# Per-head sums of squares of K: one ScalarE pass and a VectorE reduction become eight ScalarE passes with an accumulator

**Profiler page.** How to read it: one execution, slowest core, us unless ns; L and a number is a source line. 1 busy time by engine, 2 the same in 40 slices (tenths; PEclk the granted TensorE clock), 3 DMA queues, 4 the chain that set the end, 5 groups by cost and what they waited for, 6 DMA issues and landing times.

```text
span 10934.7 us, 103401 instructions; the slowest of 8 cores (10916.3 to 10934.7 us)
## 1 busy us (share of the span) xinstructions
PE 5837.5 (53%) x29554; PEld 2738.8 (25%) x29865; DVE 4851.3 (44%) x16593; ACT 2673.6 (24%) x4510; POOL 137.6 (1%) x272
## 2 busy tenths in 40 slices
PE   3344545533444454343545543445455588777788
PEld 1122222212222222122222221122222233333333
DVE  4555545555555455555554545555555111111111
ACT  2222222222222222222222222222222122221121
POOL 0000000000000000000000000000000100000000
PEclk5555555555555555555555555555555799999999
DMA  0000000000000000000000000000000501111100
GB/s 18 20 3 18 2 18 2 13 8 18 20 1 3 18 3 18 20 1 20 2 19 1 3 18 20 2 18 3 16 1 1 106 27 31 39 39 39 39 28 33
DMA packets 67319, 192.32 MB, mean 18 GB/s; under 512 B 9192, under 2 KB 9232, under 8 KB 66768
## 3 DMA queue, kind: packets, MB, share of 16 engines
q0 software_dynamic: 36864, 83.90, 3.9%
q1 hardware_dynamic: 29904, 101.79, 2.8%
HBM read 168.89 MB, written 67.11 MB: 22 GB/s over the span
## 4 chain that ended last, share of the span: by engine, by line
PE 40%; DVE 35%; issue 13%; ACT 7%; DMA 2%; another core or an unknown queue 2%; DVEq 1%; POOL 0%; ACTq 0%; SPq 0%; POOLq 0%
DVE S_sb L736 8%; DVE PT L822 7%; PE ps_c L838 7%; PE pt_x L812 5%; PE pt_y L812 5%; PE ps_b L1097 4%; PE ps_a L1097 4%; PE ps_c L1074 4%; PE ps_d L1074 4%; DVE mcol L753 2%; DVE qn_tok L591 2%; DVE kst L617 2%; DVE S_sb L746 2%; DVE qst L520 2%; ACT P_B L783 2%
## 5 line engine op out<-in xcount | busy, mean ns | idle before, releaser
L783 ACT ACTIVATE P_A<-S_sb,negm,rstdq_win 128x256 bf16<-128x256 f32 (+15 forms) x512 | 661.5, 1292 | 3602.1 <-PE pt_y L812 2569.8
L838 PE MATMUL ps_c<-PT,vst 128*64 128x512 bf16 (+3 forms) x2560 | 734.4, 556 | 1189.1 <-DVE PT L822 1189.1
L723 PE MATMUL ps_s<-kst,qst 128*128 128x512 bf16 (+2 forms) x1265 | 649.2, 530 | 585.0 <-DVE S_sb L736 430.0
L822 DVE COPY PT<-pt_y 128x1024 bf16<-128x1024 bf16 (+2 forms) x640 | 374.2, 585 | 1089.9 <-PE pt_y L812 1089.9
L822 DVE COPY PT<-pt_x 128x1024 bf16<-128x1024 bf16 (+1 forms) x640 | 407.8, 637 | 1012.7 <-PE pt_x L812 1012.3
L736 DVE TENSOR_SCALAR_CACHE_REDUCE S_sb<-ps_s 128x512 f32<-128x512 f32 (+2 forms) x1152 | 673.7, 614 | 321.9 <-remote 196.2
L783 ACT ACTIVATE P_B<-S_sb,negm,rstdq_win 128x256 bf16<-128x256 f32 (+15 forms) x512 | 661.3, 1292 | 525.0 <-DVE negm L766 524.4
L812 PE MATMUL pt_x<-id_bf,P_A 128*128 128x128 bf16 x2304 | 358.6, 305 | 696.4 <-ACT P_B L783 675.5
L1109 DVE TENSOR_SCALAR ybf<-ps_a,b2col 128x512 bf16<-128x512 f32 x64 | 48.1, 751 | 1354.1 <-PE ps_a L1097 1354.1
L605 PE MATMUL pt_y<-id_bf,qn_tok 128*64 128x128 bf16 x1024 | 132.1, 310 | 883.5 <-DVE qn_tok L591 883.5
L838 PEld LDWEIGHTS ps_c<-PT,vst 128*64 128x64 bf16 x2560 | 204.9, 128 | 1492.7 <-issue 1492.7
(11 more groups left out here) (189 smaller groups left out, 8595.4 us busy)
## 6 DMA issues: line engine op xcount, KB each, us to landing
x_buf<-x SPq DMA_DIRECT2D x64, 512.0 KB, 7.0
x2s<-x_buf POOLq DMA_DIRECT2D x64, 512.0 KB, 6.2
x_buf<-x2s SPq DMA_DIRECT2D x64, 512.0 KB, 7.3
y<-x_buf SPq DMA_DIRECT2D x64, 512.0 KB, 4.3
xln<-x POOLq DMA_DIRECT2D x64, 256.0 KB, 3.8
xln<-x2s POOLq DMA_DIRECT2D x64, 256.0 KB, 5.2
w1b<-W POOLq DMA_DIRECT2D x32, 256.0 KB, 8.8
w2b<-W POOLq DMA_DIRECT2D x32, 256.0 KB, 8.4
```

The lines of the kernel that those rows point to most:

```text
L723: P.step("pe", lambda t, h=h, qt=qt, off=off, w=w, ps=ps: t.matmul(ps[:, 0:w], qstack[h][:, qt * 128:(qt + 1) * 128], kstack[h][:, off:off ...
L783: P.step("ac", lambda a, P_sb=P_sb, po0=po0, klen=klen, slot=slot, spar=spar, rc=rc: a.activation(out=P_sb[:, po0:po0 + klen], in_=S2[spar ...
L822: P.step("dv", lambda v, par=par, qt_min=qt_min: v.tensor_copy(PT2[par][:].rearrange("p (h f) -> p h f", f=512) [:, :, qt_min * 128:512], ...
L838: P.step("pe", lambda t, hi=hi, grp=grp, v0=v0, par=par, qt_min=qt_min, j=j, nj=nj: t.matmul(ps_c[hi * HD:(hi + 1) * HD, qt_min * 128:512] ...
```

**Starting point.**

| what | value |
|---|---|
| median of 3 runs | 10936.27 us |
| profiled execution, own time | 10936.49 us |
| its span, slowest core | 10934.7 us |
| busy: TensorE, VectorE, ScalarE | 5837.5, 4851.3, 2673.6 us |
| one unit of q, k and v late in the trace, start to start of k's square | 11.88 us |
| busy in 12 us of that stretch: VectorE, ScalarE | 6.91, 3.07 us |
| granted TensorE clock in that stretch | 0.50 |
| k's reduction by VectorE | 128 times, median 686 ns |
| k's square by ScalarE | 128 times, median 577 ns in three of its four tiles |

**Task.**

```python
def _rms_norm(x, w):
    ms = jnp.mean(jnp.square(x), axis=-1, keepdims=True)
    return x * jax.lax.rsqrt(ms + EPS) * w
q_c_norm = _rms_norm(q_c, q_norm_w)
...
k_c, v_c = (kv[..., :HD], kv[..., HD:])      # HD = 64
k_c_norm = _rms_norm(k_c, k_norm_w)
k_r = jnp.einsum('bhtd,rd->bhtr', xh, W_KR)
...
scores = jnp.einsum('bhqd,bhkd->bhqk', q, k) * scale
```

**Patch.** Only the k branch is touched. The square of the 128x512 block becomes eight squares of 128x64, each with `accum_out` into one column of `msq`. The reduction by VectorE and the two handovers around it are gone; the logarithm waits for ScalarE alone. The q branch keeps its square and its reduction.

```diff
-                        P.step("ac", lambda a, ps=ps: a.activation(
-                            out=sqp_bf[:], in_=ps[:, 0:GW],
-                            func=AF.Square),
-                            wait=[(pe_pr, mm_done)] + r_sqp.waits(),
-                            inc=ac_pr)
+                        for hh in range(HHALF):
+                            P.step("ac", lambda a, hh=hh, ps=ps: a.activation(
+                                out=sqp_bf[:, hh * HD:(hh + 1) * HD],
+                                in_=ps[:, hh * HD:(hh + 1) * HD],
+                                func=AF.Square,
+                                accum_out=msq[:, hh:hh + 1]),
+                                wait=([(pe_pr, mm_done)] + r_sqp.waits()
+                                      + r_msq.waits()) if hh == 0 else [],
+                                inc=ac_pr if hh == HHALF - 1 else None)
+                        r_sqp.set(ac_pr)
                         sq_mark = ac_pr.n
-                        P.step("dv", lambda v: v.tensor_reduce(
-                            out=msq[:],
-                            in_=sqp_bf[:].rearrange(
-                                "p (h f) -> p h f", f=HD),
-                            axis=AX.X, op=ALU.add),
-                            wait=[(ac_pr, sq_mark)] + r_msq.waits(),
-                            inc=dv_pr)
-                        r_sqp.set(dv_pr)
-                        red_mark = dv_pr.n
                         P.step("ac", lambda a: a.activation(
                             out=ln8[:], in_=msq[:], func=AF.Ln,
                             bias=c_rmseps[:], scale=c_inv64[:]),
-                            wait=[(dv_pr, red_mark), ac_pr], inc=ac_pr)
+                            wait=[(ac_pr, sq_mark)], inc=ac_pr)
```

**Outcome.** Change in run time: +0.38%.

The changed kernel takes 10976.21 us in the median (before: 10936.78 us, 10 runs each). The ratio is 1.0038, interval 1.0028 to 1.0049: slower by 0.4%, some 40 us. In some executions one die runs longer at a lower clock; the medians count those runs, the ratios leave them out, and every line shown here is of a core on an undisturbed die.

What follows compares the result with a forecast made beforehand. The prediction took each unit's chain of handovers between VectorE, ScalarE and TensorE as the bound, no engine being full. K's piece grows from 1.52 to 2.6 us, 1.07 us a unit, times 128 about 137 us: 11073 us, range 11010 to 11190 us.

Steps and rivals of the forecast that it cites:

- k's square to logarithm lies wholly on the path: K branch: VectorE has nothing else queued that it may run there, so this 1.52 us piece counts fully, 128 times.
- at most 0.94 us: K branch: removing the reduction and both handovers saves at most 1.52 us less the 0.58 us square.
- a 64-column piece: ScalarE, k's short squares with reads: 0.30 us taken for each, between 0.26 and 0.43 us; seven are 2.1 us.
- The lower bound: K's short squares: 0.26 us a piece, from the 1024-column Square; 0.78 us more a unit, 11036 us.
- The part from a read to the next operation: ScalarE, within each piece: the next operation follows a read by 0.10 us.
- The part from start to read: ScalarE, within each piece: 0.96 us for a 1024-column Square, less 960 columns at 0.83 ns, leaves 0.16 us.
- the upper bound: K's short squares: 0.43 us a piece, from the exponential with scale and bias columns; 2.1 us more a unit, 11205 us.
- The tail: End of k's chain: the last piece with its read takes 0.39 us, its handover to the logarithm some 0.1 us.
- nothing else moved: Whole unit: only k's square to logarithm was counted as changing, 2.6 us against 1.52 us, 1.07 us more.
- The strongest other way: K's short squares overlap their reads fully, one every 0.15 us; chain stays 1.5 us, time 10936 us; no separate chance given.

**Why the prediction missed the size.**

The main cause of the measured +39.4 us (10936.78 to 10976.21 us) is the series of eight short squares and reads on ScalarE, on a chain that nothing else fills: 1.82 us from k's square to its logarithm where it was 1.52 us, 128 times. With four squares of 128 columns it was 1.21 us and the median 10904.6 us, with one of 512 columns 0.77 us and 10848.4 us (10942.65 us before on their chip). A second, small cause is a wait that came to light, 0.05 us a unit.

- **That k's square to logarithm lies wholly on the path: right.** The unit grew by 0.35 us, the sum of the two distances that changed in it.
- **That at most 0.94 us could be saved by the reduction and its handovers: right as a bound.** A single square with a sum and no reduction brought square to logarithm from 1.52 to 0.77 us, 0.75 us less.
- **That a 64-column piece, a square with its read, takes 0.30 us, from bounds of 0.26 and 0.43 us: wrong, and this is the step that failed.** It took 0.196 us. Seven pieces are 1.37 us and not 2.1 us, which is 0.73 us a unit or 93 us of the 97 us by which the forecast of 11073 us was too high. The lower bound gave 11036 us and was too high as well.
- **Where the piece was mis-sized.** The part from a read to the next operation was right, 0.10 us against 0.095 us. The part from start to read was taken from a Square of 1024 columns in SBUF: 0.96 us less the columns at 0.83 ns left 0.107 us fixed, 0.16 us with 64 columns. k's square reads PSUM. A Square of 512 columns in PSUM has its read after 0.48 us, 0.05 us fixed, and one of 64 columns after 0.10 us. The trace before had the sign of it: the Square from SBUF was busy for 1.056 us at 1024 columns and the one from PSUM 0.577 us at 512, and less their columns that is 0.203 and 0.150 us. With 0.057 us off, a piece is 0.20 us, and with the 0.45 us measured behind the last piece's start the chain is 7 x 0.20 + 0.45 = 1.85 us, 0.33 us more than before, and the time 10979 us. The Trainium skill, Perfetto Trace Analysis, Optimizing Scalar/DVE Operations, gives ScalarE a data-access overhead of about 93 ns on SBUF and 51 ns on PSUM; by that rule the fixed parts from start to read agree, 107 and about 50 ns.
- **Memory or type?** The Square from SBUF read bf16 and the one from PSUM f32, and no run changed one alone. An estimate from other rows of the trace before speaks for the memory. In SBUF, with 8 f32 columns, the logarithm with two column operands was busy for 392 ns and the exponential with one for 301 ns, so an operand is 91 ns, and without operands and columns 203 ns are left (301 - 91 - 7). The exponential of 512 f32 columns in SBUF with two operands, 811 ns, leaves 202 ns. That is the 203 ns of the bf16 Square in SBUF and not the 150 ns of PSUM. The estimate supposes that the function makes no difference; a Copy and a Square of 512 columns in PSUM both took 577 ns.
- **That the piece might come near the upper bound, a sum of the exponential's terms: wrong.** The exponential of 128 columns takes its scale and bias from columns, k's square from constants. The step from 0.26 to 0.30 us alone was 36 us (0.04 x 7 x 128).
- **The tail, 0.39 us for the last piece and 0.1 us of handover: nearly right.** The logarithm started 0.45 us after the last square.
- **That nothing else moved: missed.** The exponential followed the logarithm after 0.54 us instead of 0.48 us. With a buffer of its own for it, the distance was 0.49 us.
- **The strongest other way, squares that follow each other every 0.15 us with no change of the time: didn't come about.** With their sums they followed each other every 0.196 us. Squares without sums did so every 0.10 us, yet that form, with the reduction kept, lost about 54 us by its timeline (1.94 us from square to logarithm instead of 1.52 us, 128 times).

**What to carry to other kernels.**

To take a reduction off VectorE by splitting one ScalarE operation into n with a sum each, compare chain with chain: here each cut of the 512 columns put some 0.15 us on the chain (0.44 us for three cuts, 1.05 us for seven), while a single square with its sum in place of the reduction with its handovers was worth 0.75 us. So eight pieces lost. Four gained, but they give four sums, and eight heads need eight. Ask first where the wait is: the same edit at q, whose reduction stood behind other work in VectorE's order, made the unit 1.71 us shorter and the kernel 10718.12 us, although the eight pieces stayed on the chain there too. Take the price of a short operation from one that reads the same memory and has the same kind of operands; and when a wait goes, look for others that it had covered.

**What the runs showed of the hardware.**

- Short squares in a row show longer and longer records, from 0.20 to 0.26 us with sums and up to 0.30 us without, while with sums their distance stays at 0.196 us. So the busy time of one overstates its price in a row; start to start tells it. The Trainium skill, ScalarE: Activation LUTs, What ACT_TABLE_LOAD costs, puts an ACTIVATE with constants at 186 ns plus 0.833 ns a column, with some 93 ns of overlap back to back. For 64 columns that is an estimate of 239 ns, and 146 ns from start to start. The first lies near the records with sums (medians 230 to 234 ns, from 202 to 266 ns); the second doesn't hold here, where 0.10 us was measured for squares in PSUM without a sum.
- What waits for the last one does pay its longer record. From the start of the last read to the logarithm, ScalarE took 0.35 us with eight pieces (7851.76 to 7852.11), 0.30 us with four and 0.29 us with one; the read was busy for 0.25, 0.21 and 0.19 us of it, and the logarithm started some 0.10 us after its end each time, though the wait is of the engine for itself. A chain on one engine is not free of handovers.
